# An image-embedding stage written out column by column: loads in column pieces, a centred projection, late-awaited position rows

## The chip, the core and the metric

The kernel runs on one core of a Trainium2 chip. The metric is the device time of one execution in microseconds (us), as the median of several runs. The kernel before took 1270.73 us (three runs, 1270.67 to 1270.78).

## The reference

The program embeds 32 images and 32 texts, mixes the joint sequence with a linear recurrence, and sends every row through a mixture of experts. The change concerns the first part, and what it shares with the second:

```
# images: 32 x 3 x 224 x 224, patches of 16 x 16 x 3 = 768 values, 14 x 14 patches
x = layernorm(patches) * ln1_g + ln1_b          # over the 768 values
x = x @ W_proj + b_proj                         # 768 -> 192
x = layernorm(x) * ln2_g + ln2_b                # over the 192 values
x = concat([cls_token, x]) + pos_embedding
# texts: features gathered from token and variable tables, layernorm, two linear layers with gelu
h = concat([x, text])
h = h + mixer(layernorm(h));  h = h + experts(layernorm(h))
```

The mixer's recurrence decays with sigmoid(A); tables of its powers are made once, ahead of it.

## The kernel before, in words

The kernel is a row of blocks, each with a program for every engine; a block starts when all engines have ended the one before. The first block is embed_images. It also builds the mixer's tables (MixerTables) and gathers the rows of the token and variable tables for the text stage, embed_text, which follows.

Images are worked in four groups of eight. A group lies in a tile xg of 112 partitions (8 images x 14 patch rows), each with 48 x 224 values; there are two such tiles. One step is a **column**: the patch at one of the 14 places along the width, for all 112 partitions. So there are 4 x 14 = 56 columns. For each column:

- VectorE takes the statistics of the patch (x_stats, L388: two bn_stats over 384 values). When a group has all 14, x_moments (L395 to L404) makes the variances, ScalarE's root (L285) takes the square root, and x_scales (L409, L410) makes scale and shift.
- ScalarE normalises the patch into xc (normalise, L288). TensorE turns it in six transposes (turn, L340). ScalarE copies the result to xt in two halves (take, L295, L296). TensorE projects it with twelve matmuls (project, L348) into one of two PSUM banks.
- VectorE adds the bias while it reads PSUM (y_take, L438) and takes the statistics of the 192 outputs (y_stat, L443). One group later it subtracts the mean and multiplies by ln2_g (scale_mul, L449), multiplies by the scale and adds the position rows (scale_add, L456), and takes the statistics that the next stage wants (scale_stats, L463). SP stores the rows when a group is done (store_rows, L96).

The loops over columns are hardware loops of two columns per turn; the order of the work on each engine is written out by hand, and engines wait for one another with counting semaphores. An engine works strictly in its program's order, and so does each DMA queue: a wait holds up everything behind it on the same engine.

SP's queue loads, in this order: group 0 in two halves of the patch rows (L204), the variable table's columns (L207 to L212), position rows and class rows (L214 to L217), all of group 1 (L198). Then it waits for the variable table and stores it, waits for the mixer's tables and stores them, loads two vectors of decays back (tables.store, L992 to L1002), and loads groups 2 and 3 in pieces of eight and six columns (L225 to L228), each when the piece's place in xg is free. ScalarE's queue loads token ids, weights and vectors (L270 to L276). GpSimd loads the mixer's four inputs (tables.load). VectorE's program begins with the token ids, then waits for group 0's first half, makes its statistics, folds ln1_g into the weights (wg, L495), spreads ln1_b (b1w, L496), and goes on with the second half. Ahead of the first column ScalarE also makes Sigmoid, Ln and Exp for the tables (tables.functions, L1031 to L1038), with GpSimd's multiplication (L1057) between Ln and Exp.

In the text stage SP first loads weights and vectors, then stores the last four columns of group 3, and later loads the finished rows back.

Of the kernel before, what the change touches and what calls it, by code (L numbers as in the profile page):

```python
# [19 lines left out]
F32 = mybir.dt.float32  # L20
# [5 lines left out]
B = 32  # L26
D = 192
# [73 lines left out]
def embed_images(nc, io, dr, keep):  # L101

    with ExitStack() as ctx:
# [3 lines left out]
        def sem(name):  # L107
# [9 lines left out]
        b1w = sb("b1w", [128, KC, R])  # L117
        wg = sb("wg", [128, KC, D])
        bias1 = sb("bias1", [R, D])
# [13 lines left out]
        muy = sb("muy", [R, GRID])  # L133
# [12 lines left out]
        ps_t = [[bank(nc, ctx, f"ps_t{j}{k}", [128, 3, R]) for k in range(2)]  # L146
                for j in range(2)]
        ps_y = [bank(nc, ctx, f"ps_y{j}", [R, D]) for j in range(2)]
        ps_b = bank(nc, ctx, "ps_b", [R, D])
        ps_i = bank(nc, ctx, "ps_i", [TXT, 2, B])  # L150

        x_in = [[sem(f"x_in{j}{n}") for n in range(2)] for j in range(2)]
        w_in = sem("w_in")
        w_ready = sem("w_ready")
        x_std = sem("x_std")
# [7 lines left out]
        bias_mm = sem("bias_mm")  # L163
        y_var = sem("y_var")
        y_sqrt = sem("y_sqrt")
        y_mid = sem("y_mid")
        y_scaled = sem("y_scaled")
        row_done = sem("row_done")
        tick = keep["tick"]
# [10 lines left out]
        COLS_IN, TAB_MADE, TAB_STORED = 16 * 7, 16 * 7 + 2, 16 * 8 + 2  # L180
# [10 lines left out]
        PIECES = ((0, 8), (8, GRID))  # L191
        W_LOADS = 6

        @block.sync
        def _(sp):
            def whole(g):
                for b in BORDER:
                    sp.dma_start(xg[g][b:R:GB, :, :].rearrange("r (c p) w -> r c (p w)", c=CH),  # L198
                                 xv[g * GB + b].rearrange("h c p w -> h c (p w)")).then_inc(x_in[g % 2][0], 16)

            for n in range(2):
                rows = slice(n * PATCH // 2, (n + 1) * PATCH // 2)
                for b in BORDER:
                    sp.dma_start(xg[0][b:R:GB, :, :].rearrange("r (c p) w -> r c p w", c=CH)[:, :, rows, :]  # L204
                                 .rearrange("r c p w -> r c (p w)"),
                                 xv[b][:, :, rows, :].rearrange("h c p w -> h c (p w)")).then_inc(x_in[0][n], 16)
            sp.dma_start(vt[:, :, 0:NF], io["L0_txt_var_family_onehot"].rearrange("(p j) f -> p j f", p=128)  # L207
                          ).then_inc(tab, 16)
            for n, name in enumerate(["var_outer_norm", "var_inner_norm", "var_has_outer", "var_has_inner"]):
                sp.dma_start(vcol[:, n, :], io["L0_txt_" + name].rearrange("(p j) -> p j", p=128)).then_inc(tab, 16)  # L210
            for n, name in enumerate(["var_family_id", "var_group_id"]):
                sp.dma_start(vint[:, n, :], io["L0_txt_" + name].rearrange("(p j) -> p j", p=128)).then_inc(tab, 16)  # L212
            for b in BORDER:
# [4 lines left out]
            whole(1)  # L218
            sp.wait_ge(tab, TAB_MADE)
            sp.dma_start(dr["var_tab"].rearrange("(p j) f -> p (j f)", p=128), vt[:].rearrange("p j f -> p (j f)")  # L220
                          ).then_inc(tab, 16)
            tables.store(sp)
            for g in range(2, NGRP):
                for n, (lo, hi) in enumerate(PIECES):
                    sp.wait_ge(x_normed, GRID * (g - 2) + hi)  # L225
                    for b in BORDER:
                        for c in range(CH):
                            sp.dma_start(xg[g % 2][b:R:GB, c * PATCH:(c + 1) * PATCH,  # L228
                                                   lo * PATCH:hi * PATCH],
                                         xv[g * GB + b][:, c, :, lo * PATCH:hi * PATCH]).then_inc(x_in[g % 2][n], 16)  # L230
# [6 lines left out]
        def _(pool):  # L237
# [5 lines left out]
            pool.wait_ge(const, 4)  # L243
# [7 lines left out]
            tables.load(pool)  # L251
            tables.constants(pool)
            tables.work(pool, x_rstd)

# [5 lines left out]
            pool.wait_ge(tab, TAB_STORED)  # L260
# [7 lines left out]
        def _(act):  # L268
            for n, name in enumerate(("x_txt", "itok_BS_0_4095")):
                act.dma_start(idr[:, n, :], io[name]).then_inc(ids, 16)  # L270
# [4 lines left out]
            for tile, name in ((bias1, "L0_tok_b_proj"), (g2, "L0_tok_ln2_g"), (b2, "L0_tok_ln2_b")):  # L275
                act.dma_start(tile[:], io[name].partition_broadcast(R)).then_inc(w_in, 16)  # L276
# [4 lines left out]
            tables.functions(act)  # L281

            def root(g):
                act.wait_ge(x_std, g + 1)
                act.activation(rs[g % 2][:], ve[g % 2][:], ACT.Sqrt).then_inc(x_sqrt, 1)  # L285

            def normalise(g, w, j):
                act.activation(xc[j][:], xg[g % 2][:, :, bass.ds(w * PATCH, PATCH)], ACT.Identity,  # L288
                               bias=nb[g % 2][:, bass.ds(w, 1)], scale=rs[g % 2][:, bass.ds(w, 1)]
                               ).then_inc(x_normed, 1)  # L290

            def take(i, j):
                act.wait_ge(turned, i + 1)
                act.wait_ge(projected, i + 1)
                act.copy(xt[j][:, 0:3, :], ps_t[j][0][:])  # L295
                act.copy(xt[j][:, 3:6, :], ps_t[j][1][:]).then_inc(turned_out, 1)  # L296

            act.sem_inc(projected, 2)
# [4 lines left out]
            def steps(g, lo, hi):  # L303
                with act.Fori(lo, hi) as p:
                    for j in range(2):
                        take(g * GRID + 2 * p + j, j)
                        normalise(g, 2 * p + 2 + j, j)

            root(0)
            act.wait_ge(x_rstd, 1)  # L310
            normalise(0, 0, 0)
            normalise(0, 1, 1)
            for g in range(NGRP):
                steps(g, 0, EARLY)
                if g:
                    root_y(g - 1)
                steps(g, EARLY, GRID // 2 - 1)
                for j in range(2):
                    take(g * GRID + GRID - 2 + j, j)
                    if g + 1 == NGRP and j == 0:  # L320
                        root_y(g, 0, CUT)
                    if g + 1 < NGRP:
                        if j == 0:
                            root(g + 1)
                            act.wait_ge(x_rstd, g + 2)
                        normalise(g + 1, j, j)
# [6 lines left out]
        @block.tensor  # L333
        def _(pe):
            def turn(i, j):
                pe.wait_ge(x_normed, i + 1)
                pe.wait_ge(turned_out, i + 1)
                flat = xc[j][:, :, :].rearrange("r a q -> r (a q)")
                for k in range(KC):
                    t = pe.transpose(ps_t[j][k // 3][:, k % 3, :], flat[:, k * 128:(k + 1) * 128],  # L340
                                     keep["ident"][0:R, 0:R])
                t.then_inc(turned, 1)

            def project(i, j):
                pe.wait_ge(turned_out, i + 3)
                pe.wait_ge(y_taken, i + 1)
                for k in range(KC):
                    m = pe.matmul(ps_y[j][:], xt[j][:, k, :], wg[:, k, :], start=(k == 0), stop=(k == KC - 1))  # L348
                m.then_inc(projected, 1)

            pe.sem_inc(turned_out, 2)
            pe.sem_inc(y_taken, 2)
            pe.wait_ge(const, 7)
            pe.wait_ge(ids, IDS_FLOAT)
            for n in range(2):
                t = pe.transpose(ps_i[:, n, :], idf[:, n, :], keep["ident"][0:B, 0:B])
            t.then_inc(ids, 1)
            pe.wait_ge(w_ready, 1)
            for k in range(KC):
                m = pe.matmul(ps_b[:], b1w[:, k, :], wp[:, k % 2, k // 2, :], start=(k == 0), stop=(k == KC - 1))  # L360
            m.then_inc(bias_mm, 1)
            turn(0, 0)
            n = NGRP * GRID
            with pe.Fori(0, n // 2 - 1) as p:
                for j in range(2):
                    turn(2 * p + 1 + j, 1 - j)
                    project(2 * p + j, j)
            turn(n - 1, 1)
            project(n - 2, 0)
            project(n - 1, 1)  # L370

        @block.vector
        def _(dve):
# [7 lines left out]
            def x_arrived(g, n):  # L381
                loads = sum((1 if i == 0 else (n == 0) if i == 1 else CH) * GB for i in range(g % 2, g + 1, 2))
                dve.wait_ge(x_in[g % 2][n], 16 * loads)

            def x_stats(g, w):
                half = CH * PATCH // 2
                for k in range(2):
# [41 lines left out]
            def col(t, w):  # L429
                return t[:, bass.ds(w, 1), :].rearrange("r a d -> r (a d)")  # L430
# [2012 lines left out]
```

## Time and profile before

| | us |
|---|---|
| median of three runs | 1270.73 |
| the profiled execution, its own time | 1267.55 |
| span of the profiled execution, first to last instruction | 1265.8 |
| first normalise of the image stage (L288) | 39.67 |
| SP's first issue in the text stage | 238.58 |

The span is one execution on the profiler's clock; times of instructions count from its start. PE is TensorE, DVE is VectorE, ACT is ScalarE, POOL is GpSimd, and SP, SPq and ACTq are DMA queues of SyncE and ScalarE. A row of the timeline names start, duration, engine, line, operation, and output <- input; in brackets stands the idle time before it and what ended it.

### The profile page before, as it was taken

What the parts mean: (1) busy time and instruction counts of PE and PEld (TensorE: products, weight loads), DVE (VectorE), ACT (ScalarE), POOL (GpSimd) and SP (SyncE); (2) the same over time, 40 slices, a digit from 0 to 9 for tenths busy, and PEclk for the clock granted to TensorE, in tenths of its full rate; (3) what the DMA queues carried; (4) which work ended last, traced back from release to release, by engine and by line L of the source; (5) the groups of instructions that cost most, each with busy time, mean ns of one, the idle gap of its engine ahead of it and who ended that gap; (6) DMA issues with size and microseconds to landing.
All of it is one profiled execution on the core that took longest, in us unless ns stands there. A gap on an engine that the chain in (4) does not pass through costs nothing. (4 is left out here: it accounts for less than half of the span.)

```text
span 1265.8 us, 35316 instructions
## 1 busy us (share of the span) xinstructions
PE 1058.9 (84%) x12843; PEld 1001.9 (79%) x12843; DVE 756.9 (60%) x2335; ACT 673.2 (53%) x1531; POOL 385.5 (30%) x388
## 2 busy tenths in 40 slices
PE   1398988157559999999997599993899999999998
PEld 0388988034449889898995599993899999999998
DVE  3276986866482655647456377775455555555554
ACT  3255664047382424243343266653677777777775
POOL 6777400330001211203122035555133223233232
PEclk9688999578599999999998699996899999999999
DMA  8865521231401334244344789972111111111110
GB/s 201 192 92 132 133 63 49 75 159 48 160 1 32 87 80 129 69 131 106 94 114 121 229 273 295 310 237 84 46 48 49 53 47 48 50 52 50 51 51 18
DMA packets 161294, 134.74 MB, mean 106 GB/s; under 512 B 77556, under 2 KB 150250, under 8 KB 160078
## 3 DMA queue, kind: packets, MB, share of 16 engines
q1 hardware_dynamic: 147166, 112.32, 33.0%
q0 software_dynamic: 10384, 17.49, 4.4%
q10 hardware_dynamic: 3600, 3.01, 0.9%
q8 instruction: 91, 1.49, 0.5%
q14 instruction: 53, 0.43, 0.1%
HBM read 90.07 MB, written 43.53 MB: 106 GB/s over the span
## 5 line engine op out<-in xcount | busy, mean ns | idle before, releaser
L2329 PE MATMUL ph<-zt,wc 64*128 64x128 f32 x3204 | 197.9, 273 | 1.8 <-ACT ht L2230 1.3
L2321 PE MATMUL py<-w2c,ht 64*128 64x192 f32 x2136 | 195.8, 327 | 1.0 <-DVE yb L2271 1.0
L2329 PEld LDWEIGHTS ph<-zt,wc 64*128 64x128 f32 x3204 | 194.8, 189 | 2.1 <-ACT zt L2224 2.1
L2209 POOL DMA_INDIRECT out_dram<-ob,xr x89 | 109.6, 1232 | 271.5 <-DVE ob L2275 267.5
L2230 ACT ACTIVATE ht<-ph,wc 128x128 f32<-128x128 f32 x534 | 158.0, 381 | 50.8 <-PE ph L2329 50.8
L2321 PEld LDWEIGHTS py<-w2c,ht 64*128 64x128 f32 x2136 | 174.8, 188 | 1.3 <-issue 1.3
L348 PE MATMUL ps_y<-wg,xt 128*112 128x192 f32 x672 | 126.6, 341 | 28.7 <-DVE yg L438 28.7
L348 PEld LDWEIGHTS ps_y<-wg,xt 128*112 128x112 f32 x672 | 113.3, 186 | 30.7 <-DVE yg L438 26.4
L1445 POOL TENSOR_TENSOR bd<-rr,mc 128x656 f32<-128x656 f32 x48 | 61.6, 1283 | 235.6 <-PE pb L1602 135.5
L2240 ACT COPY w2c<-w2e 128x1152 f32 x89 | 102.6, 1153 | 44.0 <-PE py L2321 43.7
L2269 DVE TENSOR_TENSOR yb<-py,b2e 128x192 f32<-128x192 f32 x89 | 31.9, 358 | 155.4 <-PE py L2321 155.4
L1849 POOL DMA_INDIRECT xs<-row,sli x82 | 82.1, 1002 | 98.9 <-DVE row L2103 37.1
L1561 PE MATMUL pa<-wi,xa 64*85 64x96 f32 x2048 | 97.7, 245 | 3.3 <-POOL mc L1438 3.0
L1649 PEld LDWEIGHTS pa<-gp,x 85*128 85x128 f32 x768 | 92.1, 192 | 9.7 <-ACT x L1478 3.5
L1649 PE MATMUL pa<-gp,x 85*128 85x128 f32 x768 | 93.0, 275 | 2.9 <-ACT x L1478 2.9
L1561 PEld LDWEIGHTS pa<-wi,xa 64*85 64x85 f32 x2048 | 90.8, 153 | 4.7 <-POOL mc L1438 3.3
L1929 PE MATMUL p<-wo,y 128*128 128x192 f32 x492 | 93.0, 341 | 0.8 <-DVEq L2023 0.5
L1929 PEld LDWEIGHTS p<-wo,y 128*128 128x128 f32 x492 | 82.3, 196 | 1.1 <-DVEq L2023 0.7
L1478 ACT ACTIVATE x<-pa 85x384 f32<-85x384 f32 x64 | 31.1, 486 | 71.2 <-PE pa L1561 67.1
L2281 DVE COPY wc<-w1e 128x1158 f32 x89 | 67.4, 758 | 0.1
L1455 DVE COPY x<-pa 85x384 f32<-85x384 f32 x64 | 35.4, 554 | 48.4 <-PE pa L1561 47.1
L1602 PE MATMUL pb<-bd,hs 128*128 128x328 f32 x192 | 61.7, 444 | 1.3 <-DVE y L1530 0.9
(331 smaller groups left out, 1899.3 us busy)
## 6 DMA issues: line engine op xcount, KB each, us to landing
y<-yd SPq DMA_DIRECT2D x41, 384.0 KB, 4.9
gp<-kd SPq DMA_DIRECT2D x48, 246.0 KB, 2.8
xr<-xs SPq DMA_DIRECT2D x89, 98.0 KB, 1.9
yd<-yt SPq DMA_DIRECT2D x24, 336.0 KB, 3.1
hb<-h SPq DMA_DIRECT2D x41, 192.0 KB, 5.5
yd<-yt SPq DMA_DIRECT2D x20, 384.0 KB, 3.4
xg<-in_x SPq DMA_DIRECT2D x48, 112.0 KB
xg<-in_x SPq DMA_DIRECT2D x16, 294.0 KB
```

The costliest lines, as they stand in the source:

```text
L348: m = pe.matmul(ps_y[j][:], xt[j][:, k, :], wg[:, k, :], start=(k == 0), stop=(k == KC - 1))
L1561: return pe.matmul(pa[2 * (m % 3) + u][0:W, c * EB:(c + 1) * EB], src, wi[r, f // 2, k * EB:(k + 1) * EB], start=start, stop=(f == 2), ski ...
L1602: pe.matmul(pb[q][:, 0:4 * Q], ht[g % 2][:].rearrange("s b c -> s (b c)"), bd[g % 2][:, 4 * q:4 * q + 4, :].rearrange("s e t -> s (e t)"), ...
L1649: mm = pe.matmul(p[:, i * 128:(i + 1) * 128], x[:, g * GE + c, :], cols(g % 3, c), start=True, stop=True)
L1849: pool.indirect_dma_start(dr["xs"], bass.IndirectOffsetOnAxis(ap=sli[j][:, t:t + 1], axis=0), row[j][:, t, :], None, bounds_check=bound, o ...
L1929: m = pe.matmul(po[q % 2][:, i, 0:D], yt[q][:, k, 1 - i, :], keep["wo"][:, k, :], start=(k == 0), stop=(k == KO - 1))
L2209: pool.indirect_dma_start(out, bass.IndirectOffsetOnAxis(ap=xr[i % XB][:, ROW - 1:ROW].bitcast(I32), axis=0), ob[i % NB][:], None, bounds_ ...
L2230: act.activation(ht[i % NB][:, c, :], ph[c % 4][:, c // 4, :], ACT.Gelu, bias=wc[i % NB][:, WE + c:WE + c + 1]).then_inc(act_ok, 1)
L2240: act.copy(w2c[i % 2][:], w2[:, :, bass.ds(ex * D, D)]).then_inc(act_ok, 1)
L2281: dve.tensor_copy(wc[i % NB][:], w1[:, bass.ds(ex[i] * WB, WB)]).then_inc(wc_ok, 1)
L2321: m = pe.matmul(py[h][:], ht[i % NB][r, k, :], w2c[i % 2][r, k, :], start=(k == 0), stop=(k == FC - 1))
L2329: return pe.matmul(ph[c % 4][:, c // 4, :], wc[i % NB][r, f:f + 128], zt[i % NB][r, part, :], start=start, stop=stop, skip_group_check=True)
```

## The change

- SP and ScalarE load group 0 in pieces of eight (FIRST) and six columns for one image and channel each: 24 pieces for columns 0 to 7, of which SP issues 16 (BY_SP) and ScalarE 8, then as many for columns 8 to 13. Group 1 follows on SP at once, position and class rows after it. Groups 2 and 3 keep their pieces. The variable table's columns are loaded after group 2.
- ScalarE loads the mixer's inputs (before: GpSimd) and its weights first, makes Sigmoid and Ln between the two sets of pieces, and Exp after its last load. The token ids and ln2_b come last; ln2_b and the position rows are awaited together at pair 6.
- GpSimd stores the mixer's tables and the variable table itself. The two vectors of decays are loaded back by SP in the text stage, ahead of its other inputs from b_in on.
- The projection is centred: VectorE takes from the folded weights each row's mean over the outputs and the first row, PE sums included, so that the projected rows have mean zero. Value 0 of each normalised patch is a constant one (set once), and row 0 of the weights is the centred bias. So adding the bias and subtracting the mean fall away: y_take multiplies by ln2_g out of PSUM, and the statistics are read from PSUM.
- The columns are written out, without hardware loops. y_take takes a pair of columns from one PSUM bank. ScalarE copies both halves in one instruction, and normalises in two (15 values, then 47 x 16).
- Statistics of the patches go in parts (PARTS1): 8 and 6 columns of group 0, 6 and 8 of group 1, all of groups 2 and 3; STATS_AT says after which pair which columns are done, ROOT_AT after which take() ScalarE makes a part's root.

The core of the diff:

```diff
@@ sync
-            (group 0 in halves; variable columns; positions; whole(1); wait; store var_tab; tables.store(sp))
+            for b, c in first_rows()[:BY_SP]:
+                piece(sp, 0, b, c, 0, FIRST, x_in[0])
+            for b, c in first_rows()[:BY_SP]:
+                piece(sp, 0, b, c, FIRST, GRID, x_rest[0])
+            for b in BORDER:
+                sp.dma_start(xg[1][b:R:GB, :, :]..., xv[GB + b]...).then_inc(x_in[1], 16)
...
             for g in range(2, NGRP):
-                for n, (lo, hi) in enumerate(PIECES):
+                for lo, hi, landed in ((0, FIRST, x_in), (FIRST, GRID, x_rest)):
                     sp.wait_ge(x_normed, GRID * (g - 2) + hi)
...
@@ gpsimd
-            tables.load(pool)
             tables.constants(pool)
             tables.work(pool, x_rstd)
+            tables.store(pool)
...
-            pool.wait_ge(tab, TAB_STORED)
+            pool.wait_ge(tab, TAB_MADE)
+            pool.dma_start(dr["var_tab"]..., vt[:]...).then_inc(tables.out, 16)
+            pool.wait_ge(tables.out, tables.STORED + 16)
@@ scalar
+            tables.load(act)
             act.dma_start(wp[:, :, :, :]..., wv).then_inc(w_in, 16)
...
+            for b, c in first_rows()[BY_SP:]:
+                piece(act, 0, b, c, 0, FIRST, x_in[0])
+            tables.decays(act)
+            for b, c in first_rows()[BY_SP:]:
+                piece(act, 0, b, c, FIRST, GRID, x_rest[0])
...
+            tables.exponentials(act)
...
+            root(0)
+            normalise(0)
+            normalise(1)
+            for i in range(N):
+                take(i)
+                if i in ROOT_AT:
+                    root(ROOT_AT.index(i))
+                if i + 2 < N:
+                    normalise(i + 2)
+                g, w = divmod(i, GRID)
+                if g and w == 3:
                     root_y(g - 1)
@@ tensor
+            for i in range(N):
+                project(i)
+                if i + 2 < N:
+                    turn(i + 2)
@@ vector
+            weights()
+            dve.wait_ge(x_in[0], 16 * GB * CH)
+            x_stats(0, 0, FIRST)
+            x_moments(0)
+            x_scales(0)
...
+            dve.wait_ge(x_rest[0], 16 * GB * CH)
+            x_stats(0, FIRST, GRID)
+            x_moments(1)
+            for n in range(N // 2):
+                g, p = divmod(n, HALF)
+                if g and p == 0:
+                    y_moments(GRID * g)
+                if g and p == 2:
+                    y_scales(g)
...
+                y_take(n)
+                if g and p >= 2:
...
+                        scale_rows(g - 1, share[p - 2], share[p - 1])
...
+                if n in (6, 7):
+                    dve.wait_ge(pos_in, 16 * LATE_LOADS)
+                    positions(n - 6)
+                if n == 16:
+                    variable_table()
+                for part, cols in STATS_AT[n]:
...
+                    x_stats(PARTS1[part][0], *cols)
+                    if cols[1] == PARTS1[part][2]:
+                        x_moments(part)
...
+SHARE = (0, 3, 6, 9, 12, 14)
+LAST_SHARE = (0, 5, 10, 14)
+PARTS1 = ((0, 0, FIRST), (0, FIRST, GRID), (1, 0, 6), (1, 6, GRID), (2, 0, GRID), (3, 0, GRID))
+ROOT_AT = (-1, 1, 12, 17, 26, 40)
+STATS_AT[4] = [(2, (0, 3))]
+STATS_AT[5] = [(2, (3, 6))]
+STATS_AT[6] = [(3, (6, 10))]
+STATS_AT[7] = [(3, (10, 14))]
+for _n, _cols in ((9, (0, 4)), (10, (4, 8)), (11, (8, 11)), (12, (11, 14))):
+    STATS_AT[_n] = [(4, _cols)]
+for _n, _cols in ((14, (0, 3)), (15, (3, 6)), (16, (6, 8)), (17, (8, 10)), (18, (10, 12)), (19, (12, 14))):
+    STATS_AT[_n] = [(5, _cols)]
```

## Rows read from the trace of the kernel before

**Rows 1.** TensorE's timeline of the image stage: start, us, engine, line, instructions

```profile
47.39 2.12 PE L348 MATMUL ps_y<-wg,xt 128*112 128x192 f32 x12
...
109.45 2.12 PE L348 MATMUL ps_y<-wg,xt 128*112 128x192 f32 x12
...
111.98 2.12 PE L348 MATMUL ps_y<-wg,xt 128*112 128x192 f32 x12
...
119.77 4.18 PE L348 MATMUL ps_y<-wg,xt 128*112 128x192 f32 x12 [5.10 <-DVE yg L438]
...
124.86 2.22 PE L348 MATMUL ps_y<-wg,xt 128*112 128x192 f32 x12
...
217.01 5.80 PE L348 MATMUL ps_y<-wg,xt 128*112 128x192 f32 x24 [3.55 <-DVE yg L438]
```

**Rows 2.** Waits of the image stage: us in total, times, longest

```profile
DVE yg L438 <- DMA xg<-in_x: 31.3, 3, 24.6
```

**Rows 3.** Timeline of the first 42 us, all engines

```profile
4.51 0.72 ACTq L276 DMA_DIRECT2D b<-in_L_tok_ln_b  x1
...
16.26 8.97 POOL L1057 TENSOR_TENSOR ex<-lam,mex 96x5248 f32<-96x5248 f32 x1 [8.12 <-ACT lam L1036]
19.77 6.53 DVE L488 BATCH_NORM_STATS2 st<-xg 112x6 f32<-112x384 f32 x14 [14.88 <-DMA xg<-in_x]
...
25.27 4.58 ACT L1038 ACTIVATE ex<-ex 96x5248 f32<-96x5248 f32 x1 [7.88 <-POOL ex L1057]
...
29.86 1.28 ACT L285 ACT_TABLE_LOAD   x1
...
39.67 1.95 ACT L288 ACTIVATE xc<-xg,nb,rs 112x768 f32<-112x768 f32 x2 [0.52 <-DVE nb L410]
```

**Rows 4.** Timeline of SP's DMA queue: start, us of issue, line, transfers

```profile
75.72 82.23 SPq L228 DMA_DIRECT2D xg<-in_x  x96
...
215.65 22.10 SPq L96 DMA_DIRECT2D h<-yg  x16
...
244.26 6.58 SPq L96 DMA_DIRECT2D h<-yg  x8
```

**Rows 5.** DMA issues up to 260 us: KB each, us from issue to landing

```profile
g<-in_L_tok_ln_g ACTq DMA_DIRECT2D x1, 84.0 KB, 15.7
b<-in_L_tok_ln_b ACTq DMA_DIRECT2D x1, 84.0 KB, 20.2
...
c2c<-c2d SPq DMA_DIRECT2D x1, 24.0 KB, 8.9
```

**Rows 6.** VectorE's timeline: positions, moments and scales, a stretch of group 1

```profile
69.45 1.54 DVE L524 TENSOR_TENSOR pos<-pos,b 112x1344 f32<-112x1344 f32 x1
...
135.07 0.07 DVE L395 MEMSET d<- 112x14 f32 x1
...
136.89 0.17 DVE L404 SCALAR_TENSOR_TENSOR ve<-d,m 112x14 f32<-112x14 f32 x1
...
137.62 0.17 DVE L410 SCALAR_TENSOR_TENSOR nb<-mx,rs 112x14 f32<-112x14 f32 x1
...
139.18 0.36 DVE L443 BATCH_NORM_STATS2 sty<-yg  x1
139.45 0.34 DVE L438 TENSOR_TENSOR yg<-ps_y,bias 112x192 f32 x1
139.71 1.07 DVE L456 SCALAR_TENSOR_TENSOR yg<-yg,rsy,pos  x3
```

**Rows 7.** Stretches: us, each engine's busy time (instructions), clock, DMA share, GB/s

```profile
0.00:40.00 40.00, 4.57 (x14) 3.84 (x14) 18.28 (x58) 10.87 (x9) 22.79 (x51) 0.95 0.85 199
...
100.00:110.00 10.00, 10.00 (x73) 9.92 (x72) 8.35 (x29) 6.80 (x14) 7.56 (x9) 1.00 0.55 118
```

**Rows 8.** Groups of GpSimd up to 238 us: us and mean ns, idle before

```profile
L262 POOL DMA_INDIRECT vr<-var_tab,vid x32 | 30.7, 960 | 9.8 <-issue 9.8
```

**Rows 9.** TensorE's timeline in the text stage

```profile
267.06 1.15 PE L906 MATMUL pt<-ident,ft 128*85 128x128 f32 x4 [6.04 <-ACT ft L855]
```

More of the change, by code:

```diff
@@ L190, in embed_images, with piece, first_rows @@
         h0 = dr["h0"]
-        PIECES = ((0, 8), (8, GRID))
-        W_LOADS = 6
+        N = NGRP * GRID
+        W_LOADS = 5
+        LATE_LOADS = GB + 3
+        def piece(eng, g, b, c, lo, hi, arrived):
+            eng.dma_start(xg[g % 2][b:R:GB, c * PATCH:(c + 1) * PATCH, lo * PATCH:hi * PATCH],
+                          xv[g * GB + b][:, c, :, lo * PATCH:hi * PATCH]).then_inc(arrived, 16)
+        def first_rows():
+            return [(b, c) for b in BORDER for c in range(CH)]
         @block.sync
         def _(sp):
[L196 to L212, printed above, removed]
+            for b, c in first_rows()[:BY_SP]:
[3 more added lines that the diff above has]
+            for b in BORDER:
+                sp.dma_start(xg[1][b:R:GB, :, :].rearrange("r (c p) w -> r c (p w)", c=CH),
+                             xv[GB + b].rearrange("h c p w -> h c (p w)")).then_inc(x_in[1], 16)
             for b in BORDER:
@@ L279, in _, with root, normalise, take @@
                           zrow[:]).then_inc(misc, 16)
[L281 to L289, printed above, removed]
+            tables.exponentials(act)
+            def root(part):
+                g, lo, hi = PARTS1[part]
+                act.wait_ge(x_std, part + 1)
+                act.activation(rs[g % 2][:, lo:hi], ve[g % 2][:, lo:hi], ACT.Sqrt).then_inc(x_sqrt, 1)
+            def normalise(i):
+                g, w = divmod(i, GRID)
+                part = [n for n, (pg, lo, hi) in enumerate(PARTS1) if pg == g and lo <= w < hi][0]
+                act.wait_ge(x_rstd, part + 1)
+                x = xg[g % 2][:, :, w * PATCH:(w + 1) * PATCH]
+                shift, scale = nb[g % 2][:, w:w + 1], rs[g % 2][:, w:w + 1]
+                act.activation(xc[i % 2][:, 0, 1:PATCH], x[:, 0, 1:PATCH], ACT.Identity, bias=shift, scale=scale)
+                act.activation(xc[i % 2][:, 1:, :], x[:, 1:, :], ACT.Identity, bias=shift, scale=scale
                                ).then_inc(x_normed, 1)
-            def take(i, j):
+            def take(i):
                 act.wait_ge(turned, i + 1)
[L294 to L298, printed above, removed]
+                if i >= 2:
+                    act.wait_ge(projected, i - 1)
+                act.copy(xt[i % 2][:, :, :].rearrange("p (a k) r -> p a (k r)", a=2), ps_t[i % 2]).then_inc(turned_out, 1)
             def root_y(n, lo=0, hi=GRID):
@@ L301, in root_y @@
                 act.activation(rsy[:, lo:hi], vey[:, lo:hi], ACT.Sqrt).then_inc(y_sqrt, 1)
[L303 to L307, printed above, removed]
-            root(0)
[L310 to L315, printed above, removed]
-                    root_y(g - 1)
[L317 to L326, printed above, removed]
+            root(0)
+            normalise(0)
[6 more added lines that the diff above has]
+                    normalise(i + 2)
+                g, w = divmod(i, GRID)
+                if g and w == 3:
+                    root_y(g - 1)
+            root_y(NGRP - 1, 0, CUT)
             root_y(NGRP, CUT, GRID)
@@ L361, in _ @@
[L361 to L370, printed above, removed]
+            pe.wait_ge(const, 9)
+            pe.wait_ge(w_in, 16 * W_LOADS)
+            for k in range(KC):
+                c, n = k // 2, k % 2
+                m = pe.matmul(ps_b[:], b1[:, n, c:c + 1], wp[:, n, c, :], start=(k == 0), stop=(k == KC - 1))
@@ new lines, in _ @@
+            m.then_inc(bias_mm, 1)
+            pe.wait_ge(w_ready, 1)
+            pe.matmul(ps_w, keep["ones"][0:1, :], wg[0:1, 0, :], start=True, stop=True).then_inc(w_sum, 1)
+            turn(0)
+            turn(1)
+            pe.wait_ge(w_ready, 2)
+            for i in range(N):
+                project(i)
+                if i + 2 < N:
+                    turn(i + 2)
+                if i == 0:
+                    pe.wait_ge(ids, IDS_FLOAT)
+                    for n in range(2):
+                        t = pe.transpose(ps_i[:, n, :], idf[:, n, :], keep["ident"][0:B, 0:B])
+                    t.then_inc(ids, 1)
@@ L379, in link, with x_stats @@
                 dve.wait_ge(step, done[0])
[L381 to L385, printed above, removed]
+            def x_stats(g, lo, hi):
                 half = CH * PATCH // 2
-                for k in range(2):
-                    dve.bn_stats(st[:, bass.ds(w, 1), k, :].rearrange("r a b -> r (a b)"),
-                                 xg[g % 2][:, k * half:(k + 1) * half, bass.ds(w * PATCH, PATCH)])
@@ L391, in x_moments @@
-            def x_moments(g):
-                q = st[:, :, :, :].rearrange("r w k (h s) -> r w (k h) s", h=2)
+                for w in range(lo, hi):
+                    for k in range(2):
+                        dve.bn_stats(st[:, w, k, :], xg[g % 2][:, k * half:(k + 1) * half, w * PATCH:(w + 1) * PATCH])
+            def x_moments(part):
+                g, lo, hi = PARTS1[part]
+                n, s = hi - lo, slice(lo, hi)
+                q = st[:, s, :, :].rearrange("r w k (h s) -> r w (k h) s", h=2)
+                m, v = mx[g % 2][:, s], ve[g % 2][:, s]
@@ new lines, in y_take, with y_moments @@
+            def y_take(n):
+                dve.wait_ge(projected, 2 * n + 2)
+                for j in range(2):
+                    g, w = divmod(2 * n + j, GRID)
+                    dve.tensor_tensor(yg[g % NY][:, w, 0:D], ps_y[n % 2][:, j, :], g2[:], ALU.mult)
+                    dve.bn_stats(sty[:, w, :], ps_y[n % 2][:, j, :]).then_inc(y_taken, 1)
+            def y_moments(n, lo=0, hi=GRID):
+                q, df, v = sty[:, lo:hi, :], dfy[:, lo:hi], vey[:, lo:hi]
+                dve.wait_ge(y_taken, n)
@@ L459, in scale_stats, with scale_rows @@
-            def scale_stats(g, w, n):
-                dve.wait_ge(y_scaled, g * GRID + w + n)
-                hold(dve, tick)
-                for a in range(n):
-                    dve.bn_stats(yg[g % NY][:, bass.ds(w + a, 1), D:HR].rearrange("r a d -> r (a d)"),
-                                 y_col(g, w + a)).then_inc(row_done, 1)
-            def steps(g, lo, hi, more=False, scale=0, w0=0):
-                with dve.Fori(lo, hi) as p:
-                    w = scale * p + (w0 - scale * lo)
-                    for j in range(2):
-                        y_take(g, 2 * p + j, j)
-                        if more:
-                            x_stats(g + 1, 2 * p + GRID - 2 * LATE + j)
-                        if scale:
-                            (scale_mul, scale_add)[j](g - 1, w, scale)
-                        y_stat(g, 2 * p + j)
-                    if scale:
-                        scale_stats(g - 1, w, scale)
+            def scale_rows(g, lo, hi):
+                for w in range(lo, hi):
+                    r = yg[g % NY][:, w, 0:D]
+                    dve.scalar_tensor_tensor(out=r, in0=r, scalar=rsy[:, w:w + 1], in1=pos[:, w, :],
+                                             op0=ALU.mult, op1=ALU.add).then_inc(y_scaled, 1)
+                for w in range(lo, hi):
+                    dve.wait_ge(y_scaled, g * GRID + w + 1)
+                    dve.bn_stats(yg[g % NY][:, w, D:HR], yg[g % NY][:, w, 0:D]).then_inc(row_done, 1)
@@ L479, in _, with positions @@
+            def positions(half):
+                part = pos[:, half * HALF:(half + 1) * HALF, :]
+                link(dve.tensor_tensor(part, part, b2[:, :].unsqueeze(1).to_broadcast([R, HALF, D]), ALU.add))
+            HALF = GRID // 2
+            weights()
[3 more added lines that the diff above has]
+            x_scales(0)
             dve.wait_ge(ids, IDS_IN)
             dve.tensor_copy(idf[:], idr[:]).then_inc(ids, 1)
-            dve.wait_ge(ids, IDS_TURNED)
@@ L983, in __init__ @@
         self.out = sem("m_out")
+        self.STORED = 48
     def load(self, sp):
```

297 lines of the change are left out of this document (128 added, 169 removed).

## The prediction, made before the changed kernel was run

> **What bounds the kernel now.** Everything that changes lies in the image stage and in the first microseconds of the text stage. The blocks follow one another, so what the image stage gains or loses arrives at the end in full, unless the text stage loses it again. I read four views in this order. First TensorE's own timeline [rows 1]: in the undisturbed part one patch column is 12 matmuls (L348) and 6 transposes (L340), and the next column's matmuls start 2.53 us later (111.98 − 109.45). A pair of columns is 5.06 us, all 56 columns 141.7 us. The change leaves this work as it is. So I look only for what makes TensorE wait. Second, the waits [rows 2]: VectorE spends 31.3 us on image rows (L438 waiting for xg), 24.6 of it at once. Third, the start [rows 3]: the first normalise (L288) runs at 39.67, after statistics that began at 19.77. Fourth, the end [rows 4]: the last matmul ends at 222.8 [rows 1], but the SP queue issues the last row stores until 237.75 (215.65 + 22.10), and the text stage follows at once.
>
> Call T0 the end of the first pair's matmuls: 49.5 [rows 1], 9.84 us after the first normalise. The last pair (number 27) ends at 222.8. Of these 173.3 us, 27 × 5.06 = 136.6 are work. The other **36.7 us** are waits and slow-clock matmuls.
>
> **Start.** The weights and tables now come first and the statistics of eight columns follow. What ends last before the first normalise? One candidate is ScalarE. It issues nine small loads, at most 0.72 us each [rows 3], I take 0.5, and eight pieces at SP's 0.857 [rows 4], and reaches the sigmoid at about 12. Two functions with a table load of 1.28 each put lam at about 15.3. GpSimd's 8.97 us multiply follows, while ScalarE issues eight more pieces and four small loads; then come a table load, Exp 4.58 and another table load [rows 3]: root(0) at about 31.5. The other is VectorE: the fold and centring of the weights is about 8 us (seven passes of 1152 elements or their parts, priced by the 1.54 us of 1344 elements [rows 6], and small steps), 16 statistics at 6.53/14 = 0.47 [rows 3] are 7.5, moments 1.8 (L395 to L404, 135.07 to 137.06, less 0.2 for one slow step [rows 6]). With the weights in at about 14 and the eight columns at about 20 (3.5 MB at the 199 GB/s of the first 40 us [rows 7]) it ends at 31.8. I take 32.5 for the first normalise against 39.67: **7.2 us earlier**. Bounds: 31.5, if only Exp decides, and 43, if the weights land as late as small ScalarE loads did (see the second rival). T0 becomes 42.3.
>
> All pieces now have 512 or 384 byte runs. The trace moves the 384-byte pieces at 118 GB/s with 0.55 of the engines busy, 215 GB/s if full, the big first loads at 199 with 0.85, 234 if full [rows 7]: a tenth slower at most. The Trainium skill (DMA: Bandwidth & Descriptors, Specifications) wants 512 bytes for line rate, below which it describes a read-modify-write. If that halved the 384-byte pieces, columns 8 to 13 would land some 10 us later and eat the gain above; the two rows speak against it, and I leave 3 in 100 for it in the last rival.
>
> **The loop: one wait goes, four come.** The 24.6 us wait goes: group 1 no longer stands behind positions and tables. 10.4 MB at 199 GB/s put it at about 55, its statistics start with pair 4 at 62. The later groups' pieces leave SP at 0.857 us each (82.23/96 [rows 4]): group 2 from 52 to 93, the last of group 3 at about 147, and VectorE wants them at about 160. Not late.
>
> What is late next is VectorE. ScalarE's order is written out: at columns 12, 17, 26 and 40 it stops in root() until VectorE has finished a part's moments, and neither take() nor normalise() of later columns passes it. VectorE takes the pair first and does statistics after it. Prices from the timeline [rows 6]: a take (multiply 0.26, bn_stats 0.27) 1.08 per pair; scale_rows of three 3 × 0.33 + 0.2 + 3 × 0.27 = 2.0; a column of statistics 0.93; moments 1.82; positions half 1.54; root and scales from the moments' end 0.73 (137.06 to 137.79); normalise 1.15 in two pieces (two whole ones now take 1.95 [rows 3]). Past a pair TensorE has one more column, 2.4 us, before it needs the blocked one.
> - Column 12: pair 5, 1.08 + 2.79 + 1.8 = 5.67, + 0.73 + 1.15 − 2.4 = **5.2** us.
> - Column 17: pairs 6 and 7 hold two halves of the positions, eight columns, y_moments (0.85, an estimate: seven steps like the nine of moments) and moments: 15.35 after pair 6, + 0.25 + 1.15, while TensorE has work until 9.95: **6.8**.
> - Column 26: pairs 9 to 12 ask 7.1 + 6.8 + 5.9 + 7.7 = 27.5 of VectorE in 15.2 of TensorE: 27.5 + 1.88 − 17.6 = **11.8**.
> - Column 40: pair 19 asks 6.8, 0.4 late, + 1.88 − 2.4: **6.7**.
>
> Sum 30.5. Each is followed by slow matmuls: after 5.10 us idle the first column ran at 1.2 GHz (4.18 for 2.12) and the next came 5.09 later, not 2.53 [rows 1]: 2.6 each, **10.4**. Total 40.9 against 36.7: **4.2 us lost**. The last pair ends at 42.3 + 136.6 + 40.9 = 219.8. bn_stats now reads PSUM, which no row shows; from 0.27 as here to 0.35, the whole instruction: 0 to 3 us over the four chains. ScalarE's extra piece is at most 0.2 and TensorE hides it (1.9 of 2.53 us).
>
> **End.** scale_mul is gone. After the last pair VectorE is 0.9 late, takes (1.1) and scales five rows (3.2); SP then issues eight stores at 6.58/8 = 0.82 [rows 4]. The SP queue ends at +11.8, not +14.95: **3.1 gained**. VectorE's own last rows end at +9.2, hidden behind it.
>
> **Costed at nothing.** GpSimd's three stores and its later gathers: the variable table is made at pair 16, about 159, 32 gathers at 0.96 and 0.31 of gap (9.8/32) [rows 8] end at about 206, covered by the stage's end at 231. Without the cover every us shows. The decay columns now load on SP ahead of the text stage's weights: the second took 8.9 us from issue to landing [rows 5], and win_row and all behind it may come up to 5 us later; TensorE waits 6.04 us there for normalised features anyway [rows 9]. Zero, at worst 5.
>
> **Sum.** 7.2 − 4.2 + 3.1 = 6.1. The profiled execution took 1267.55 (span 1265.8), so 1261.4 for one like it; it lies 3.2 below the median, 1270.7, which becomes **1264.6**. About 0.2%, 2.5 us, is what can be told from no change.
>
> **Rivals.**
> 1. *The stalls are smaller.* VectorE may run ahead where I put it at its pair, or lose less. If the two largest stalls (11.8 and 6.8, with 5.2 of slow clock) halved or three of the four restarts stayed fast, 8 to 12 us come on top: 1253 to 1257; with all four gone the gain is 47. Against it: every duration is from a row, and each wait is an in-order one. Chance 0.20, at about 1250.
> 2. *The weights are late: slower.* VectorE now stands at w_in before any statistics. The 84 KB loads on ScalarE's queue landed 15.7 and 20.2 us after issue [rows 5], behind the image rows. g2, issued at about 5, would land at 20.7 to 25.2, the first normalise come at 38.7 to 43.2, the time be 1271 to 1275.5. From 23 on it is slower by over 0.2%. For it: those rows. Against it: they stood behind runs of 7 KB, these stand behind 512 bytes. The Trainium skill (DMA: Bandwidth & Descriptors, Queues, rings and completion order) says that an engine turns from one queue to the next after a packet of some descriptors; by that shorter runs shorten the wait. Chance 0.18.
> 3. *The gain is eaten elsewhere.* Decay loads holding the text stage (5 us), short runs, bn_stats from PSUM at its dearest: 1268 to 1271, no change that can be told. Chance 0.12.
>
> **How the numbers follow.** The forecast has 0.50. Faster: 0.43 of it, 0.19 of the first rival: 0.62. Same: 0.05 of the forecast, 0.01, 0.05 of the second, 0.06 of the third: 0.17. Slower: 0.02, 0.13, 0.06: 0.21. The range reaches down to 1247, past most of the first rival, and up to 1277, past the late weights with the unknown bn_stats.
>
> **What would show it.** Right: first normalise at 31 to 34; no wait of VectorE for image rows over 3 us after the loop's start; ScalarE waiting for L404's successor at four places, 4 to 13 us each; matmuls at 1.2 GHz after each; last matmul near 220, the last store issued near 231.6. Wrong: weights after 20, or ScalarE waits at root() that sum to under 15 us or over 45, or a TensorE pitch other than 2.53.

## The result and the profile after

The changed kernel takes 1277.33 us (median of 5, 1275.0 to 1279.67); the kernel before has a median of 1270.73. The ratio of the means of the fast runs (1277.43 to 1269.62; a fifth run of the kernel before, at 2823, is slow and left out) is 1.0061, with a 95% interval of 1.0037 to 1.0086. So it is **slower by 0.6%**, about 8 us; the forecast was 1264.6, faster, and its range ended at 1277. The profiled span is 1274.6 (before 1265.8).

| point in the trace | before | forecast | after |
|---|---|---|---|
| first normalise (L288, now L303) | 39.67 | 32.5 | 35.38 |
| end of the first pair's matmuls | 49.5 | 42.3 | 45.85 |
| from there to the last pair's end, less 136.6 of work | 36.7 | 40.9 | 48.4 |
| last pair's end to SP's last row store issued | 14.95 | 11.8 | 11.8 |
| text stage begins | 238.58 | – | 243.44 |
| from there to the next stage's first load (L1159, now L1160) | 95.52 | 95.5 | 99.25 |

So the image stage lost 4.9 us and the text stage 3.7. Read first what VectorE did in the first 54 us:

```profile
10.91 1.47 DVE L455 TENSOR_SCALAR wg<-wp,g 128x192 f32<-128x192 f32 x6 [10.91 <-DMA g<-in_L_tok_ln_g]
...
17.93 7.87 DVE L469 COPY wg<-bias 1x192 f32<-1x192 f32 x1
25.73 7.43 DVE L392 BATCH_NORM_STATS2 st<-xg 112x6 f32<-112x384 f32 x16
...
35.46 5.60 DVE L392 BATCH_NORM_STATS2 st<-xg 112x6 f32<-112x384 f32 x12
41.00 0.06 DVE L401 MEMSET d<- 112x6 f32 x1
41.10 0.18 DVE L402 TENSOR_REDUCE m<-st 112x6 f32<-112x24 f32 x1
41.20 0.17 DVE L403 TENSOR_REDUCE mx<-st 112x6 f32<-112x24 f32 x1
41.41 3.10 DVE L404 TENSOR_SCALAR mx<-mx 112x6 f32<-112x6 f32 x1
44.55 0.18 DVE L405 TENSOR_TENSOR dev<-st,mx 112x24 f32<-112x24 f32 x1
44.77 5.58 DVE L406 TENSOR_TENSOR dev<-dev 112x24 f32<-112x24 f32 x1
...
50.67 2.71 DVE L409 SCALAR_TENSOR_TENSOR ve<-d,m 112x6 f32<-112x6 f32 x1
53.30 0.34 DVE L424 TENSOR_TENSOR yg<-ps_y,g 112x192 f32<-112x192 f32 x1
```

A copy of 192 values takes 7.87 us, and three operations on 6 to 24 values per partition take 3.10, 5.58 and 2.71; the first half's moments, eight microseconds earlier, needed 0.17 to 0.20 for each of the same lines. None of them has a wait in brackets: by the profile they have started and do not end. The same stretch on GpSimd's timeline:

```profile
16.72 8.97 POOL L1059 TENSOR_TENSOR ex<-lam,mex 96x5248 f32<-96x5248 f32 x1 [11.46 <-ACT lam L1035]
...
35.51 8.97 POOL L1083 TENSOR_TENSOR ex<-ex,c 96x5248 f32<-96x5248 f32 x1 [2.13 <-DVE nb L417]
44.56 10.44 POOL L1087 TENSOR_TENSOR ex<-ex 96x2624 f32<-96x2624 f32 x3
```

Each long VectorE operation ends where a GpSimd one does: 25.80 beside 25.69, 44.51 beside 44.48, and 50.35 beside 50.37, if the first add takes 5.81 as in e1. The copy starts at 17.60 in e1 and at 17.70 in e3, and ends at 25.81 in both. Before the change the second multiply and the adds ran from 39.81 to 59.24, in the time in which VectorE waited for image rows [rows 2], so there was nothing to hold:

```profile
39.81 8.98 POOL L1081 TENSOR_TENSOR ex<-ex,c 96x5248 f32<-96x5248 f32 x1 [6.24 <-DVE nb L410]
48.86 10.38 POOL L1085 TENSOR_TENSOR ex<-ex 96x2624 f32<-96x2624 f32 x3
...
64.70 0.36 DVE L438 TENSOR_TENSOR yg<-ps_y,bias 112x192 f32<-112x192 f32 x1 [24.63 <-DMA xg<-in_x]
```

Now that wait is gone, and the tables run beside VectorE's moments. Who pays is on ScalarE's timeline, the roots and what they waited for:

```profile
34.70 0.21 ACT L295 ACTIVATE rs<-ve 112x8 f32<-112x8 f32 x1 [3.10 <-DVE ve L409]
...
53.41 0.21 ACT L295 ACTIVATE rs<-ve 112x6 f32<-112x6 f32 x1 [12.74 <-DVE ve L409]
...
88.10 0.21 ACT L295 ACTIVATE rs<-ve 112x6 f32<-112x6 f32 x1 [6.63 <-DVE ve L409]
...
109.86 0.21 ACT L295 ACTIVATE rs<-ve 112x8 f32<-112x8 f32 x1 [8.92 <-DVE ve L409]
...
144.04 0.21 ACT L295 ACTIVATE rs<-ve 112x14 f32<-112x14 f32 x1 [12.08 <-DVE ve L409]
...
188.45 0.22 ACT L295 ACTIVATE rs<-ve 112x14 f32<-112x14 f32 x1 [7.69 <-DVE ve L409]
```

and on TensorE's, where the bracket is its idle time:

```profile
43.65 2.20 PE L354 MATMUL ps_y<-wg,xt 128*112 128x192 f32 x12
54.87 1.38 PE L344 MATMUL ps_t<-ident,xc 112*128 112x112 f32 x6 [9.01 <-ACT xc L304]
56.04 3.86 PE L354 MATMUL ps_y<-wg,xt 128*112 128x192 f32 x12
...
90.12 1.26 PE L344 MATMUL ps_t<-ident,xc 112*128 112x112 f32 x6 [4.93 <-ACT xc L304]
...
111.31 1.38 PE L344 MATMUL ps_t<-ident,xc 112*128 112x112 f32 x6 [6.65 <-ACT xc L304]
...
146.12 1.38 PE L344 MATMUL ps_t<-ident,xc 112*128 112x112 f32 x6 [10.44 <-ACT xc L304]
...
190.54 1.38 PE L344 MATMUL ps_t<-ident,xc 112*128 112x112 f32 x6 [6.05 <-ACT xc L304]
```

The last four idles are the four that were forecast. The first, 9.01 us with a slow first column behind it (3.86 for 2.12), was not. Last, the head of the text stage, on all engines:

```profile
247.13 3.71 SPq L688 DMA_DIRECT2D c2c<-c2d  x1
...
250.89 3.71 SPq L689 DMA_DIRECT2D bcol<-in_L_attn_b_in  x1
...
255.17 0.44 SPq L691 DMA_DIRECT2D win_row<-in_L_attn_W_in  x1
...
260.31 1.40 POOL L722 TENSOR_TENSOR win_row<-win_row,gam 128x576 f32<-128x576 f32 x1 [6.53 <-DMA wout_row<-in_L_attn_W_out]
...
265.33 1.02 DVE L775 TENSOR_TENSOR ft<-ps,rc 128x8 f32<-128x8 f32 x1
```

SP issues win_row 11.7 us into the stage (4.2 before); GpSimd waits 6.53 us for the rows behind it, and what follows on GpSimd then runs beside VectorE's small operations. The one shown, L775, took 1.02; the same line later in the stage, with GpSimd idle, takes 0.17 (at 298.83). How much of the 3.7 us this explains is taken up under e3.

### The profile page after: what moved, and what is told of

It reads as the page before. It is cut to its first block and busy times, and to the rows that moved or that the text cites. A ratio compares the mean times of both kernels' runs of the same rounds, so it can differ in the third digit from the quotient of the medians.

```text
span 1274.6 us, 34553 instructions
## 1 busy us (share of the span) xinstructions
PE 1069.8 (84%) x12845; PEld 1008.1 (79%) x12845; DVE 762.4 (60%) x2292; ACT 685.2 (54%) x1533; POOL 383.9 (30%) x390
## 5 line engine op out<-in xcount | busy, mean ns | idle before, releaser
L2270 DVE TENSOR_TENSOR yb<-py,b2e 128x192 f32<-128x192 f32 x89 | 31.8, 358 | 156.0 <-PE py L2322 156.0
L344 PE MATMUL ps_t<-ident,xc 112*128 112x112 f32 x336 | 46.2, 279 | 57.8 <-ACT xc L304 57.8
L344 PEld LDWEIGHTS ps_t<-ident,xc 112*128 112x128 f32 x336 | 40.6, 153 | 61.0 <-ACT xc L304 59.8
```

The lines of the kernel that those rows point to most:

```text
L344: t = pe.transpose(ps_t[i % 2][:, k // 3, k % 3 * R:(k % 3 + 1) * R], flat[:, k * 128:(k + 1) * 128], keep["ident"][0:R, 0:R])
```

## The experiments

Each ratio is to runs of the kernel before taken beside the experiment (medians 1269.05 for e1 to e4, 1269.85 for e5 and e6, 1269.09 for e7). A gain "by the ratios" is the difference of two such ratios, against the 1.0061 of the changed kernel.

**e1: GpSimd's second multiply one step later.**

```diff
-        pool.wait_ge(first_scales, 1)
+        pool.wait_ge(first_scales, 2)
```

> One constant changed: GpSimd's second table multiply waits for the second set of image scales (x_rstd 2) instead of the first. Theory (VectorE's copies and its operations with two SBUF inputs stand still while a long GpSimd multiply or add runs): L404, L406 and L409 of the second half of part 0 take 0.17 to 0.20 us again instead of 3.10, 5.58 and 2.71, the root before column 3 comes at about 42.3 instead of 53.41, the matmul idle of 9.0 us there goes to about 2, and the time falls by 11 to 12 us, to about 1265.7. First rival (the stretch comes from late image rows or from the transfers of that time): the three instructions keep their lengths or the wait moves to a DMA, and the time stays at 1277. Second rival (the tables hold the next moments instead): the moments of part 2 at pair 5 are stretched by as much, and less than half of the gain is left, 1272 or more.

Measured: 1265.6 us, ratio to the kernel before 0.9971 (0.9961 to 0.9982): one constant turns a loss of 0.6% into a gain of 0.3%, some 11 us. VectorE's timeline:

```profile
41.43 0.17 DVE L404 TENSOR_SCALAR mx<-mx 112x6 f32<-112x6 f32 x1
...
41.85 0.18 DVE L406 TENSOR_TENSOR dev<-dev 112x24 f32<-112x24 f32 x1
...
42.35 0.17 DVE L409 SCALAR_TENSOR_TENSOR ve<-d,m 112x6 f32<-112x6 f32 x1
```

The root came at 42.55 after a wait of 1.86, TensorE's idle before column 3 was gone, and the image stage ended 9.6 us sooner. (The text stage, which the edit does not touch, took 97.22 where the changed kernel took 99.25; see e3.) The multiply ran from 47.85 and nothing else was stretched: the next moments' root still waited 6.63. Both rivals fall.

**e2: no copy on VectorE.** The bias row is written by ScalarE; TensorE waits for the third count.

```diff
-                dve.tensor_copy(wg[0:1, 0, :], bias1[:]).then_inc(w_ready, 1)
+                dve.sem_inc(w_ready, 1)
...
+            act.wait_ge(w_ready, 2)
+            act.copy(wg[0:1, 0, :], bias1[:]).then_inc(w_ready, 1)
             tables.exponentials(act)
```

> ScalarE instead of VectorE writes the bias row into the weights, so VectorE has no copy to make while GpSimd's first table multiply (16.72 to 25.69) runs. Theory: VectorE's first statistics start at about 18.0 instead of 25.73, the first root waits for the root's table alone (31.6), the first normalise starts at about 32.3 instead of 35.38, and everything after moves up with it, the stretched second half included: minus 3.1 us, about 1274.2. Rival (the rows or the weights would have held VectorE until 25 anyway): VectorE waits for a transfer in place of the copy, and the time stays at 1277.

Measured: 1276.27, ratio 1.0057 (1.0038 to 1.0077); a gain of 3 was expected, and none can be told.

```profile
19.93 7.45 DVE L394 BATCH_NORM_STATS2 st<-xg 112x6 f32<-112x384 f32 x16 [1.75 <-DMA xg<-in_x]
...
31.97 0.20 DVE L418 RECIPROCAL rs<-rs 112x8 f32<-112x8 f32 x1 [2.78 <-ACT rs L297]
...
38.44 4.09 DVE L406 TENSOR_SCALAR mx<-mx 112x6 f32<-112x6 f32 x1
```

(Its lines lie two further down: L406 is L404 of the others.) The first half of the theory held: the statistics start 5.8 us sooner, now waiting 1.75 for rows, and the first root runs at 31.73, as soon as the root's table is there. But the path then goes through GpSimd: its second multiply started at 33.54, behind its small table operations, only 2.0 sooner, held the first of these operations for 4.09, and the root before column 3 came only 2.0 sooner (51.43). TensorE, idle for 10.46, also ran slowly one block longer, and by the end of the image stage 0.5 us was left. So the copy's 7.87 us cost almost nothing of their own while the second hold stood behind them.

**e3: the decay columns out of the text stage.**

```diff
-                sp.dma_start(keep["lamc"][:], ...).then_inc(w_in, 16)
-                sp.dma_start(keep["c2c"][:], ...).then_inc(w_in, 16)
...
+            sp.wait_ge(tables.out, tables.STORED)
+            sp.dma_start(keep["lamc"][:], ...).then_inc(tables.done_k, 16)
+            sp.dma_start(keep["c2c"][:], ...).then_inc(tables.done_k, 16)
             for g in range(NGRP):
                 hi = GRID if g + 1 < NGRP else CUT
```

> The two loads of the decay columns go back from the head of the text stage into the image stage (on SyncE behind the last image piece), and the text stage waits for 7 loads again. Theory: the query row load is issued about 7.5 us earlier within the text stage, GpSimd no longer waits 6.5 us for it, its input products no longer fall beside VectorE's small operations, and the text stage is shorter by 3 to 4 us: about 1273.5. Rival (the loads are hidden and the stage's length is from elsewhere, the shift of GpSimd's products by the store of the tables for one): within 1 us of 1277.

Measured: 1273.44, ratio 1.0044 (1.0028 to 1.0060), 2.2 us less by the ratios; the interval overlaps the changed kernel's (1.0037 to 1.0086), so the times alone do not show a gain.

```profile
248.30 0.43 SPq L694 DMA_DIRECT2D win_row<-in_L_attn_W_in  x1
...
254.36 1.39 POOL L725 TENSOR_TENSOR win_row<-win_row,gam 128x576 f32<-128x576 f32 x1
```

The row load leaves 4.2 us into the stage, as before the change, GpSimd's wait is gone, and the stage is 96.32 long (99.25 after, 95.52 before): 2.9 of the 3.7. But the place of the two loads need not be all of the 2.9. The text stage of e1 and e2 is the changed kernel's own, loads included, and took 97.22 and 97.35, so against these e3 gained only about 1. The other 2 us lie in the middle of the stage, where TensorE ran longer at the low level of its clock: from 46 to 55 and from 62 to 71 us into the stage the mean granted clock is 0.69 and 0.82 of full speed in the changed kernel, 0.87 and 1.00 in e1 and e2, 0.88 and 1.00 in e3. (In e5, loads also in place, it is 0.71 and 0.84, and the stage takes 99.33.) Whether the loads' place had a part in that is not shown. The image stage ended 0.6 later in this run, its waits alike; that was not followed up.

**e4: the three together.**

> The three edits together. Theory: they lie in three separate stretches and add up, 11.6 + 3.1 + 3.7 = 18.4 us less than 1277.3, about 1259, faster than the kernel before by some 12 us. Rival (what one saves is lost to the next wait): less than 14 us off, 1263 or more.

Measured: 1260.67, ratio 0.9938 (0.9919 to 0.9956): 15.6 us off by the ratios, against 18.4 expected. With the second hold gone the copy's 3 us count: the first normalise is at 32.42 and the first pair's end at 43.04, which e1 alone had at 46.19.

**e5: the multiply in eight pieces**, in the changed kernel.

```diff
-        link(tt(ex..., c2..., ALU.mult))
+        for k in range(8):
+            part = slice(k * step, (k + 1) * step)
+            link(tt(e2[:, part], e2[:, part], f2[:, part]..., ALU.mult))
```

> The changed kernel with GpSimd's second table multiply (one instruction of 8.97 us) cut into eight of some 1.2 us over an eighth of the rows each; the adds behind it (5.81, 2.9 and 1.5 us) stay whole. Theory (a VectorE instruction of the held kind waits until the GpSimd instruction that runs beside it has ended): L404 is held for at most 1.2 us instead of 3.10, L405, L406 and L409 for at most 1.2 us each, because the moments are through (at about 45) before the first long add starts; the root before column 3 comes at 44 to 47 instead of 53.41 and the time falls by 6 to 9 us, to 1268 to 1271. Rival (GpSimd's use of the memory slows VectorE as a whole, whatever the length of an instruction): the same three instructions take some 11 us together, as before, and the time stays at 1277.

Measured: 1269.22, ratio 0.9998 (0.9981 to 1.0015), 8 us less by the ratios. VectorE's rows, then GpSimd's:

```profile
41.44 0.83 DVE L404 TENSOR_SCALAR mx<-mx 112x6 f32<-112x6 f32 x1
42.31 0.18 DVE L405 TENSOR_TENSOR dev<-st,mx 112x24 f32<-112x24 f32 x1
42.52 1.15 DVE L406 TENSOR_TENSOR dev<-dev 112x24 f32<-112x24 f32 x1
...
43.99 1.05 DVE L409 SCALAR_TENSOR_TENSOR ve<-d,m 112x6 f32<-112x6 f32 x1
...
47.21 5.07 DVE L417 SCALAR_TENSOR_TENSOR nb<-mx,rs 112x6 f32<-112x6 f32 x1
```

```profile
35.53 10.84 POOL L1088 TENSOR_TENSOR ex<-ex,c 96x656 f32<-96x656 f32 x8 [2.14 <-DVE nb L417]
46.46 10.51 POOL L1091 TENSOR_TENSOR ex<-ex 96x2624 f32<-96x2624 f32 x3
```

GpSimd did the same arithmetic (10.84 us in eight instead of 8.97 in one), and no VectorE operation was held beyond 1.15 beside it. L417 met the uncut first add and took 5.07. A hold ends with the one GpSimd instruction beside it, and that decides against a general slowing.

**e6: roots early.** Are the four idles that are left in the image stage what the forecast took them for, waits for moments that are made a pair too late?

```diff
-PARTS1 = (..., (2, 0, GRID), (3, 0, GRID))
-ROOT_AT = (-1, 1, 12, 17, 26, 40)
+PARTS1 = (..., (2, 0, FIRST), (2, FIRST, GRID), (3, 0, FIRST), (3, FIRST, GRID))
+ROOT_AT = (-1, 3, 12, 18, 26, 34, 40, 48)
+MOMENTS_AT = {11: 4, 15: 5, 18: 6, 22: 7}
```

(and the statistics' pairs to suit; moments from part 4 on stand right behind y_take; the rest of the edit is in the expectation)

> The three edits of the last run, and in addition every root's statistics one pair earlier: groups 2 and 3 in two parts of 8 and 6 columns, the root two columns ahead of its part (columns 12, 18, 26, 34, 40, 48, and 3 in place of 1 for the second half of part 0), the position sums at pairs 5 and 6, and the small table rows issued ahead of group 2's pieces. Theory (the idle of TensorE before columns 14, 19, 28 and 42 is the wait for moments that VectorE makes one pair too late, with a cold restart behind each): of the 28.5 us of idle (5.0, 6.8, 10.5, 6.2) and some 10 us of slow restarts 25 to 38 go, the time is 1223 to 1236. Rival (VectorE has no room for statistics one pair earlier beside its row scaling, or the rows are not there): the idle comes back before other columns, less than 15 us are won, 1246 or more.

Measured: 1233.03, ratio 0.9726 (0.9698 to 0.9753). The idles before columns 14, 28 and 42 are gone; of the one before column 19 there are 1.29 left, before column 20. The waits of TensorE on image tiles are now these, nearly all of the first line the start, and the second new (a row says what waited, on what, us in total, times, longest):

```profile
PE ps_t L350 <- ACT xc L310: 18.7, 2, 17.4
...
PE ps_y L360 <- DVE sty L431: 5.1, 1, 5.1
```

The new one is VectorE's wait for the stores of group 0's rows, and on SP's timeline one small load took 13.18 us to issue:

```profile
DVE yg L430 <- DMA h<-yg: 7.3, 1, 7.3
```

```profile
43.37 13.18 SPq L220 DMA_DIRECT2D vcol<-in_L_txt_var_outer_norm  x1
```

**e7: rows out sooner.** The small table rows go back behind group 2's pieces, the decay columns behind the stores of group 0's rows.

> The last kernel with two things moved on SyncE: the small table rows go back behind group 2's pieces (ahead of them, one issue took 13.18 us and held the pieces up), and the decay columns go behind the stores of group 0's rows. Theory (the one idle left, 5.08 us before pair 21 with a cold restart of some 2.5 us, is VectorE's wait of 7.3 us for group 0's rows to leave their buffer, and they leave late because their issues queue behind the last pieces and the two columns): the issues of the stores start 8 to 9 us sooner, the wait is gone, and 7 us are won: 1226 or so, 3.3% below the kernel before. Rival (the transfers themselves, not their issue, are what is late, or group 2's pieces gain nothing): less than 2 us are won, 1231 or more.

Measured: 1224.87, ratio 0.9647 (0.9627 to 0.9666), **3.5% faster than the kernel before**, where 1226 was expected. The issue of the vcol load takes 0.66 (at 95.90), VectorE's wait for the stores is gone, and of TensorE's waits in the image stage this is left, nearly all of it the start:

```profile
PE ps_t L352 <- ACT xc L312: 18.5, 2, 17.2
```

## Why the prediction was wrong, and where it was right

The forecast as a span is 1265.8 − 6.1 = 1259.7; measured 1274.6. The 14.9 us between are three terms of the table: the first pair 3.55 later (2.9 of it in the first normalise), the loop's excess 7.5 more, the text stage 3.7 more, 14.8 together. The 7.5 are a stall that was not forecast, worth 10.0 (e1, without it, has an excess of 38.4), less 2.5 that the four forecast ones fell short.

1. **The step that failed is the overlap of GpSimd with VectorE.** The prediction placed GpSimd's 8.97 us multiply behind lam, and asked only what Exp would wait for. It did not ask what VectorE does meanwhile, and the part "Costed at nothing" names GpSimd's stores and gathers but not its multiplies. The fold's own durations were right (10.91 to 17.93 is 7.0, "about 8"), the weights were there before 14, and Exp and the table load ended at 31.59 as forecast (31.5); but the copy behind the fold took 7.87 and put root(0) at 34.70, where e2 has it at 31.73. That GpSimd held the copy is argued from the common end and from the other holds; no run moves the first multiply. In the loop the prediction said "one wait goes, four come"; five came, and the fifth, at column 3, is 9.0 us of idle with a slow restart, gone in e1. One of the prediction's own signs of being wrong came with it: the waits at root() sum to 51.2, over 45, and without the 12.74 at column 3 to 38.4. The Trainium skill (SBUF — State Buffer, SBUF: two separate sides) says that VectorE and GpSimd share one pair of ports, that it is locked for a whole instruction, and that only VectorE's operations with two SBUF inputs or in a 2-port mode need it. The rows agree: statistics, reductions and the memset ran at their usual length beside the same multiply, as did everything that reads PSUM; the two-input operations were held until GpSimd's instruction ended, save L405, which fell between two of them. The copy and L404, a tensor_scalar with one input, were held as well; which mode they ran in no row shows. The trace of the kernel before had a hold too: in its text stage a copy (L814, 128x32) took 1.17 from 250.37 on and ended at 251.54, where a GpSimd instruction (L722) ended at 251.48; after the change, with GpSimd waiting, the same copy (L817) took 0.19.
2. **The text stage was mis-sized**: 0 in the sum, 5 at worst, 3.7 measured. The two loads' place is between about 1 and 2.9 of it; some 2 are a clock that stayed low longer, and 0.8 were left in e3, unexplained. "TensorE waits 6.04 us there anyway" was no cover: the wait it named ends with VectorE and GpSimd, and it is these that the late row load pushed together. Row loads went out 7.5 us later into the stage (11.7 for 4.2), not "up to 5".
3. **The four column stalls were right**: 5.2, 6.8, 11.8, 6.7 forecast; 4.93, 6.65, 10.44, 6.05 measured, with bn_stats from PSUM at 0.35 as bounded. In e1 these idles are 28.2 of the 38.4, so a slow restart costs some 2.5 each (2.6 forecast). Right, too, were the tail (11.8 and 11.8, with the stores issued from 236.20, 5.4 after the last pair, for 5.2 forecast), the missing wait for rows, and the hidden gathers (done 30.8 us ahead of the text stage).
4. **The rivals**: the weights were not late (fold begun at 10.91; whether the shorter runs in front of them had a part in that, no run shows); the stalls were not smaller. Of the third, the decay loads came true in part. The first put the price of all four stalls at 47 with the rest of the gain; e7, which has none of them, is 44.2 below the kernel before. The mechanism that decided was in none of them; the slower side had 0.21 for another reason.

Two sums of the prediction do not come out, with no weight for the result: the start's terms (14 + 8 + 7.5 + 1.8) give 31.3, not 31.8, and the gathers (159 + 32 × 1.27) end at 199.6, not 206.

With the missed terms taken out, in e4, the forecast's sum nearly stands: the span is 1259.3 beside 1259.7. That it is so close is luck: the first pair ends at 43.04 (42.3), the excess in the loop is 38.3 (40.9), and the text stage takes 96.28 (95.5). The start has its number by the other path: VectorE's moments were done at 27.6 and it then waited 4.40 for root(0), so Exp and the table load decided, not VectorE's 31.8. And e6 shows that the forecast's largest term, the four stalls with their slow restarts, was the thing to mend: 33 us of span came back when each root's moments were made one pair sooner (with the other moves of that edit, not tried apart). That such a reordering paid was no part of the prediction.

## What to carry to other kernels

When a wait is removed, list what ran beside it: work that was free because another engine stood still may now hold that engine up, and a trace shows it as a tiny operation with a far too long duration that ends with the neighbour's. Put GpSimd's long elementwise instructions where VectorE makes statistics or reads PSUM, or cut them; here one changed constant was worth 0.9%. And where an in-order engine stops for a value, see first whether the value can be made one step earlier.

## What the runs showed of the hardware that was not expected

A VectorE copy of one partition by 192 values took 7.87 us and a tensor_scalar of 6 values per partition 3.10, each to the end of a GpSimd instruction; between two GpSimd instructions, 0.08 us apart (44.48 to 44.56), one VectorE operation got through (L405, 0.18), and the next was held for the whole of the following one. Issues of small loads can block their queue: in the text stage the issue of the c2 column and the one behind it took 3.71 us each, and one of the 4 KB table rows 13.18 where it stood behind the image, position and class rows (e6), 9.95 behind group 0's rows in the kernel before, and 0.66 behind group 2's pieces (e7). Why was not followed up.
